# Reordering the prologue of a two-layer attention kernel

## The diff under test

The x load is cut into six pieces instead of five, and the load of `w1` moves from ScalarE's queue to SyncE's, behind the pieces. GpSimd pools the first half in two steps of four images, starts the second half's column sums only when the first half's `xp` is done, and the rest of that pooling when the cluster keys are ready. VectorE normalises `xc` ahead of `xp`, TensorE projects the clusters ahead of the keys, and ScalarE moves the first half's second keys. The numbers of filling matmuls change, and parts of the second half's work move to later places.

```diff
-LOADS = [(0, 4), (4, 6), (6, 8), (8, 12), (12, 16)]
+LOADS = [(0, 2), (2, 4), (4, 6), (6, 8), (8, 12), (12, 16)]
...
+            sp.dma_start(w1_sb[0:C, :], w1).then_inc(s_w, 16)
...
-            pooling(0)
+            for first in (0, 4):
+                pool_columns(first, first + 4)
+                pool_rows(first, first + 4)
             pool_clusters(0)
+            pool.wait_ge(e_xp, PI)
+            pool_columns(PI, B)
+            pool.wait_ge(e_kc2, 2)
+            pool_rows(PI, B)
+            pool_clusters(1)
             chain(g_.memset(wqkv_sb[C:128, :], 0.0))
             g_.memset(xn[C:128, :, :, :], 0.0).then_inc(s_padded, 1)
             pool.wait_ge(s_padded, 1)
-            pooling(1)
-            pool_clusters(1)
...
-            act.dma_start(w1_sb[0:C, :], w1).then_inc(s_w, 16)
...
-            run((root_vars, normalise_pooled, move_keys0, move_clusters, move_points, square_points, move_values,
-                 move_last_values, soft_exps, move_features, assign_exps), 0)
-            normalise_pooled(1)
+            run((root_vars, normalise_pooled, move_clusters, move_keys0, move_keys1, move_points, square_points,
+                 move_values, move_last_values, soft_exps, move_features, assign_exps), 0)
+            normalise_pooled(1, left_out=1)
             move_up(0)
+            normalise_pooled(1, done=PI - by_vector[1] - 1)
             residual(2)
             run((move_keys0, move_clusters), 1)
             residual(3)
-            move_points(1)
...
-                    run((square_points, move_keys1), 1)
+                    run((move_keys1, move_points, square_points), 1)
...
-            keep_warm(16)
+            keep_warm(21)
...
-            keep_warm(14)
-            run((project_keys0, project_clusters, project_keys1, project_points, project_values_left,
-                 similarities, project_values_right, point_norms), 0)
-            keep_warm(5)
+            keep_warm(4)
+            run((project_clusters, project_keys0, project_keys1, project_points, similarities, project_values_left,
+                 project_values_right, point_norms), 0)
             run((hard_sums, soft_sums), 0)
             group_means(0, 1)
-            keep_warm(8)
+            keep_warm(3)
             run((cluster_norms, point_products, project_features), 0)
             group_vars(0, 1)
-            keep_warm(5)
+            keep_warm(3)
             spread_norms(0)
-            keep_warm(12)
+            keep_warm(10)
             upsample(0)
-            keep_warm(5)
+            keep_warm(2)
             mix_features(0, (0, 1))
-            run((project_keys0, project_clusters), 1)
+            project_keys0(1)
             group_means(1, 0)
-            project_keys1(1)
+            project_clusters(1)
             group_vars(1, 0)
-            project_points(1)
             mix_features(0, (2, 3))
             project_q((0, 0))
             project_k((0, 0), True)
             project_v((0, 0))
+            project_keys1(1)

             pe.wait_ge(e_x1, PP)
             scores((0, 0))
+            project_points(1)
...
-            run((cluster_keys, move_keys1), 0)
+            cluster_keys(0)
...
             aggregate(1, 0)
+            center(1, 0)
             residual_sum(0, 1)
-            center(1, 0)
+            variance(1, 0)
             residual_stats(0, 1)
-            cluster_keys(1)
-            variance(1, 0)
             shifts2(0)
...
             residual_sum(0, 3)

+            cluster_keys(1)
             residual_stats(0, 2)
```

More of the change, by code:

```diff
@@ L407, in _, with pool_columns, pool_rows @@
             g_.iota(part_id[:, :], [[0, 1]], base=0, channel_multiplier=1).then_inc(s_masks, 1)
[L409 to L416, removed]
+            def pool_columns(first, after):
+                loaded(pool, first, after)
+                xv = x_sb[:, first:after, :, :].rearrange("p b r (c j) -> p (b r) c j", j=2)
+                chain(g_.tensor_tensor(pool_h[:, H * first:H * after, :], xv[:, :, :, 0], xv[:, :, :, 1], ALU.add))
+            def pool_rows(first, after):
+                ph = pool_h[:, H * first:H * after, :].rearrange("p (a j) c -> p a j c", j=2)
+                pooled = pool_sb[:, first:after, :].rearrange("p b (r c) -> p (b r) c", c=AG)
                 g_.tensor_tensor(pooled, ph[:, :, 0, :], ph[:, :, 1, :], ALU.add).then_inc(e_pool, 1)
-                pool.wait_ge(e_pool, g + 1)
+                pool.wait_ge(e_pool, after // 4 - (after == B))
             def pool_clusters(g):
@@ L547, in root_vars, with normalise_pooled @@
                 a.activation(table[:, 1:2], zeros[:, 0:1], ACT.Exp)
-            def normalise_pooled(g):
+            def normalise_pooled(g, left_out=0, done=0):
                 act.wait_ge(e_scale, g + 1)
-                act.wait_ge(e_pool, g + 1)
-                for b in range(PI * g + by_vector[g], PI * (g + 1)):
+                act.wait_ge(e_pool, g + 2)
+                for b in range(PI * g + by_vector[g] + done, PI * (g + 1) - left_out):
                     a.activation(xp[0:C, b, :], pool_sb[:, b, :], ACT.Identity, bias=shift[:, b:b + 1],
@@ L787, in project_clusters @@
             def project_clusters(g):
+                pe.wait_ge(s_w, 32)
                 pe.wait_ge(e_xc, g + 1)
@@ L1202, in normalise_pooled @@
                 dve.wait_ge(e_scale, g + 1)
-                dve.wait_ge(e_pool, g + 1)
+                dve.wait_ge(e_pool, g + 2)
+                dve.wait_ge(e_poolc, g + 1)
+                link(v.tensor_tensor(xc[0:C, b, :], poolc[:, b, :], bc(scale64[:, b].unsqueeze(2), few), ALU.mult))
+                v.tensor_tensor(xc[0:C, b, :], xc[0:C, b, :], bc(shift[:, b].unsqueeze(2), few), ALU.add).then_inc(e_xc, 1)
                 for i in range(PI * g, PI * g + by_vector[g]):
@@ L1206, in normalise_pooled @@
                                     ).then_inc(e_xp, 1)
[L1207 to L1213, removed]
             def move_values(g):
```

## The computation

```python
# block 0, on _gn(x)
y = einsum('bchw,cd->bdhw', x, W1) + b1        # five streams: points, keys0, values0, keys1, values1
# per modality i: k, v pooled to 8x8 (ka, va) and to 2x2 cluster centres (kc, vc)
aggs.append(_cluster_agg(ka, kc, va, vc, hard=i == 0))   # -|kc - k|^2, one-hot or softmax over clusters, weighted sum of v
sim = sim_alpha * _cosine(agg, pa) + sim_beta
assign = softmax(sim, axis=1)
out = einsum('bmc,bmn->bcn', agg, assign)      # then resized 8x8 -> 16x16, times W2, plus b2
# block 1, on _gn(x): q, k, v by w_qkv, windows of 8x8, softmax(q k + pos + masks) v, times w_out, plus b_out
x = x + block0(_gn(x))
x = x + block1(_gn(x))
```

## The kernel as it stood

| | us |
|---|---|
| median of three timed runs | 238.16 |
| the three runs | 230.36, 238.33, 238.16 |
| the profiled execution's own time | 230.74 |
| its span in the trace | 229.0 |
| start of the first projection (keys0, L785) in the chain of waits | 15.92 |
| start of the similarities (L846) in the chain of waits | 19.82 |
| start of the hard sums (L875) in the chain of waits | 23.99 |
| start of the mixing into the first pairs (L959) in the chain of waits | 36.00 |
| start of the first window's normalisation (L1493) in the timeline | 42.87 |

### One profiled run, no edit

How to read it: one execution, slowest core, us unless ns; L and a number is a source line. 1 busy time by engine, 2 the same in 40 slices (tenths; PEclk the granted TensorE clock), 3 DMA queues, 4 the chain that set the end, 5 groups by cost and what they waited for, 6 DMA issues and landing times.

```text
span 229.0 us, 10298 instructions
## 1 busy us (share of the span) xinstructions
PE 214.0 (93%) x4354; PEld 184.3 (80%) x4354; DVE 197.4 (86%) x403; ACT 158.5 (69%) x340; POOL 51.4 (22%) x94
## 2 busy tenths in 40 slices
PE   7599999889999999999989799999999999999883
PEld 7597985468889887788778688888888888888673
DVE  4797777779999998999996999899999989999960
ACT  2654047584667777777758588888888888888662
POOL 7793534101005103000202032005002200500241
PEclk9979999999999999999999999999999999999999
DMA  6910000000000001000010001000000100000011
GB/s 161 257 29 3 1 3 0 3 3 3 4 3 3 3 3 31 9 3 1 3 39 6 0 3 40 4 0 19 15 0 0 34 0 0 8 26 0 3 37 37
DMA packets 5376, 4.57 MB, mean 20 GB/s; under 512 B 1953, under 2 KB 5250, under 8 KB 5346
## 3 DMA queue, kind: packets, MB, share of 16 engines
q1 hardware_dynamic: 5120, 3.95, 7.0%
q10 hardware_dynamic: 226, 0.19, 0.4%
HBM read 2.56 MB, written 1.57 MB: 18 GB/s over the span
## 4 chain that ended last, share of the span: by engine, by line
PE 57%; DVE 27%; issue 7%; ACT 3%; DMA 2%; POOL 2%; DVEq 0%; POOLq 0%; ACTq 0%
PE banks L1007 8%; PE banks L992 7%; PE banks L1018 6%; PE banks L1035 6%; PE banks L973 6%; PE banks L984 6%; PE banks L1050 6%; PE banks L761 6%; DVE ssum L1447 4%; DVE smax L1450 4%; DVE score L1443 4%; DVE score L1457 3%; DVE score L1461 3%; DMA x_sb<-in_x 2%; PE banks L959 1%
## 5 line engine op out<-in xcount | busy, mean ns | idle before, releaser
L498 POOL TENSOR_TENSOR fin_img<-fin,x 96x96 f32<-96x96 f32 (+2 forms) x28 | 19.1, 712 | 113.0 <-ACT fin L681 113.0
L1443 DVE TENSOR_TENSOR score<-banks,bias 128x768 f32<-128x768 f32 x32 | 30.6, 955 | 8.7 <-PE banks L1007 8.3
L658 ACT ACTIVATE score<-score 128x768 f32<-128x768 f32 x32 | 26.8, 839 | 12.4 <-DVE score L1457 12.4
L664 ACT ACTIVATE prob_t<-banks 128x768 f32<-128x768 f32 x32 | 25.9, 810 | 10.4 <-PE banks L1018 10.1
L1461 DVE TENSOR_TENSOR score<-score,sinv 128x768 f32<-128x768 f32 x32 | 31.4, 980 | 0.0
L1050 PEld LDWEIGHTS banks<-o_sb,wout_sb 128*96 128x96 f32 x192 | 24.0, 163 | 8.1 <-issue 4.3
L1447 DVE TENSOR_REDUCE ssum<-score 128x12 f32<-128x768 f32 x32 | 30.2, 943 | 0.3 <-ACT score L658 0.3
L1457 DVE TENSOR_TENSOR score<-score,smax 128x768 f32<-128x768 f32 x32 | 30.4, 950 | 0.0
L1018 PE MATMUL banks<-ident,score 128*128 128x128 f32 x192 | 26.6, 275 | 3.9 <-DVE score L1461 3.7
L1450 DVE TENSOR_REDUCE smax<-score 128x12 f32<-128x768 f32 x32 | 30.2, 943 | 0.0
L992 PE MATMUL banks<-wqkv_sb,xn 128*128 128x384 f32 x64 | 29.2, 538 | 0.9 <-ACT q_sb L639 0.9
(11 more groups left out here) (158 smaller groups left out, 296.6 us busy)
## 6 DMA issues: line engine op xcount, KB each, us to landing
out<-fin_img SPq DMA_DIRECT2D x7, 192.0 KB, 2.1
x_sb<-in_x SPq DMA_DIRECT2D x3, 384.0 KB, 6.5
wqkv_sb<-in_L_conv_w_qkv SPq DMA_DIRECT2D x1, 432.0 KB, 7.2
x_sb<-in_x SPq DMA_DIRECT2D x2, 192.0 KB, 5.1
bias<-in_L_conv_pos_emb SPq DMA_DIRECT2D x16, 2.0 KB
w_sb<-in_L_conv_W ACTq DMA_DIRECT2D x1, 180.0 KB
wout_sb<-in_L_conv_w_out SPq DMA_DIRECT2D x1, 144.0 KB, 7.2
interp_sb<-in_interp SPq DMA_DIRECT2D x1, 128.0 KB, 6.7
```

The lines of the kernel that those rows point to most:

```text
L1443: v.tensor_tensor(by_half(fresh), two[1][:, :, 0:HALF].rearrange("p i (a j) -> p i a j", j=WT), bc(bias[:, wn, :].unsqueeze(1).unsqueeze(1 ...
```

## Measured

The edit cost 0.64% of the run time.

The changed kernel takes 233.9 us in the median of 42 executions (230.48 to 235.62), the kernel before 230.54 us in the median of 42 (230.14 to 238.33); the 238.16 us in the table ahead of the prediction was the median of the first three. The ratio is 1.0064, 95% interval [1.004, 1.0087]: slower, clear of the noise but by less than 2%. It leaves out executions more than 1.5% above the fastest of the same kernel, nearly half of the changed kernel's, so it is smaller than the ratio of the medians, 233.9 / 230.54 = 1.015. The profiled execution is one of the longest, 235.46 us; its span is 233.7 us, and the mean granted clock of TensorE over it is 0.949 against 0.993 before.

The account below looks back on a forecast made before the run. One long chain of small steps in the first 45 us was taken to set the time. Savings of 2.9 + 3.3 + 0.7 = 6.9 us, kept at 6, led from 230.7 us to 225 us, range 221 to 232.

Parts of the forecast that it names:

- The cluster input comes sooner once GpSimd's second pooling is held back: VectorE's cluster input in the prologue: its second operation's 1.87 us, ending at 16.08 us, is interference that holding pooling back removes.
- The similarities start near 16.9 us, 2.9 us sooner: TensorE's prologue: clusters first and a short filler start the similarities near 16.9 us instead of 19.82 us, saving 2.9 us.
- The later fillers end last, and cutting them gives 3.3 us: TensorE's filler groups after the similarities outlast their data; trimming them saves 3.3 us in all.
- The three groups named: Filler groups at 22.77, 26.02 and 34.69 us, said to outlast their data by about 0.9, 1.0 and 0.8 us.
- Moving the second half's cluster keys and a statistic takes 1.5 us off the start of the first normalisation: Both put behind the first window's normalisation: its start 1.5 us earlier, 0.8 us back later as VectorE work, 0.7 us counted.
- The forecast's strongest way to no gain: With fewer fillers TensorE's clock falls to 0.50 under real matmuls, giving about 231 us; within 2% had chance 0.20.
- The price, 6.9 us: At most 6.9 us more for TensorE's real matmuls between 15.92 and 22.77 us if the clock falls.
- The range reached up to 232 us: Whole kernel: 221 to 232 us, with room above because two of three earlier timings lay 8 us over the profiled one.
- The forecast of 6 us: Whole kernel: a sum of 6.9 us saved, kept at 6 for new waits on GpSimd's later pooling.

Follow-up runs that it names:

- Six narrow matmuls at the start of TensorE's stream: Six 32-column fillers added to the bridged kernel that also has 3 and 4 fillers around the second mixing (231.94 us): 246.04 us, median of four.

## Looking back

### Why the prediction was wrong

**The main cause is TensorE's clock, let down by the smaller numbers of filling matmuls and, before the first window, by moving two projections away.** With those numbers alone, in the old order of work, the kernel took 236.37 us against 230.87 us, ratio 1.0226 [1.0186, 1.0266], and its mean granted clock was 0.948 against 0.993. With the new order and the old numbers it took 231.78 us, ratio 1.0043 [0.9998, 1.0088]: the two falls before the mixing were gone, the one before the first window stayed. With the new order, fillers in each of TensorE's early gaps ("bridged" from here on) and two projections of the second half back ahead of the second mixing, the clock was 1.0 and the time 228.52 us, ratio 0.9886 [0.9843, 0.993]. The changed kernel lies between, at 233.9 us: the order saves some 2.3 us at the full clock, and the low clock costs more. The Trainium skill (TensorE: Matmul & The Clock Gate, What's actually happening) says that a gate passes half or all of the pulses of a 2.4 GHz clock, by how busy the array has lately been; the traces agree, with stretches at 0.50 and at 1.00.

In the traced execution the loss builds up in three steps. The first fall only eats what the order wins: the weighted sums of the values were done at 25.41 us, before at 25.43 us. The second puts the mixing 1.9 us behind, and by the first window's score sum the kernel is 4.2 us late.

Step by step:

- **The cluster input comes sooner once GpSimd's second pooling is held back: right.** VectorE's last operation on it fell from 1.87 to 0.19 us and its result came at 12.34 us instead of 16.08 us; the other 2 us come with the new order, which puts it ahead of the normalised images, and no kernel varied the two apart. The Trainium skill (SBUF — State Buffer, Who interferes with whom) says that a VectorE operation with two inputs in SBUF contends with a GpSimd one that reads SBUF, not with one that only writes it. The traces agree: 1.87 us beside GpSimd's sums, and in the kernel before 0.20 us for the operation ahead of it, beside a GpSimd memset.
- **The similarities start near 16.9 us, 2.9 us sooner: wrong, and here the sum failed.** They started at 19.15 us, 0.7 us sooner, and that is order alone: half of the values' projection, 0.65 us, now stands behind them, and the point norms that follow both started at 21.96 us, before at 21.98 us. The step took the projections at the full clock while removing what kept TensorE busy ahead of them. Six projections took 5.21 us in the changed kernel and 2.79 us with the gaps bridged, where the similarities started at 16.39 us and the mixing 2.8 us sooner than before. The order of the work was judged rightly, the clock was not.
- **The later fillers end last, and cutting them gives 3.3 us: wrong.** The three groups named did end 0.8 to 1.0 us after the data of the first operation behind them, but the first of them cost next to nothing. Behind it stand two sums, and the weights of the second came from VectorE only at 24.50 us; without the group the sums ended at 25.41 us, before at 25.43 us. The others had helped to hold the clock up. With 20 records instead of 24 the longest group took 4.15 us instead of 2.88 us, because it ran at 0.50, and the mixing started at 37.91 us instead of 36.00 us.
- **Moving the second half's cluster keys and a statistic takes 1.5 us off the start of the first normalisation: 1.0 us was gained, then more lost.** The normalisation came 5.9 us after the mixing began instead of 6.9 us. From there to the first window's score sum the kernel took 7.3 us instead of 4.0 us. The clock had fallen a third time, at 43 us, so the projections of queries, keys and values took 4.2 us instead of 2.4 us; and the second half's keys, which the change puts ahead of the first scores and the forecast put at nothing, took 1.5 us. This third fall comes with the moved projections: it stayed with the old fillers and was gone with the projections put back. But TensorE then stood in the projections and the second mixing until 40.61 us, and the first query projection started 7.4 us after the mixing, as before (7.45 us).
- **The forecast's strongest way to no gain was this very clock, at 231 us with a chance of 0.20 for a change within 2%: the right mechanism, given too little.** The granted clock of 0.50 in 12 to 14 us of the kernel before showed that one early gap had been enough there. The price, 6.9 us, was that of one stretch of real matmuls, up to 22.77 us, and gives 230.7 - 6 + 6.9 = 231.6 us; three stretches fell, two of them behind that.
- **The range reached up to 232 us because two of three timings before lay near 238 us: misplaced.** Their median of three did not hold; over 42 executions the kernel before takes 230.54 us. The range ended below the 233.9 us measured, which came from the changed kernel's own clock.

What the new order was worth at the full clock is 230.87 - 228.52 = 2.3 us, with the old numbers of later fillers and the two projections back: 2.8 us at the mixing (33.22 against 36.00), less half a microsecond up to the second window. The forecast of 6 us added an earlier start by leaving fillers out to the full clock, and no kernel here had both. Whether fewer fillers in other places would keep the clock was not tried.

### What to carry to other kernels

Filling matmuls that end last in a chain of waits are not free time: before cutting one, look at the granted clock in the stretch behind it, and price the real matmuls there at half the clock. When a change empties an engine's gap or moves its work away, read the clock by stretch after it, since a low clock shows as busy time. To judge such a change, undo the order and the fillers separately; each alone told more than the total.

### What the runs showed of the hardware

Six narrow matmuls at the start of TensorE's stream changed the time from 231.94 to 246.04 us, and to 240.5 us in the one execution that had the clock at 1.0. The trace has 14.6 us of TensorE's idle time that no recorded wait explains, ten of its eleven gaps among the score matmuls of a window. Each gap ends 1.2 to 1.5 us behind the end of a load of instructions, 16 KB on a DMA queue of its own. The kernel with two projections put back, whose stream has other lengths, has 23 such loads and no gap of 0.3 us. The Trainium skill (Runtime: NRT & Kernel Launch, Instruction fetch mechanics) says that instructions are streamed in blocks of 256 and that crossing a block's edge is mostly hidden. The traces agree on the kernels without gaps; in these two it was not hidden. A window here has 122 matmuls and as many weight loads, near one block. What makes a load late in one stream and not in another is not shown.

One program also met the low clock for different lengths: the changed kernel's mean granted clock was 0.949 to 0.978 from execution to execution, and its time 235.62 to 230.48 us in step, while the kernel with the clock full throughout stayed within 228.49 to 228.53 us. The kernel before did so too: on one chip 3 of 19 executions took some 238.3 us at 0.964, the others 230.42 to 232.2 us at 0.985 to 0.997.
